# A new order for the main pipeline, alternating score matmuls, and a ternary decision by rounding

## The diff under test

It has four parts. The two ternary instructions become a scaling with an offset of 192, whose result is written as bf16 and so is rounded to a whole number, and a clip to 191..193; `pv0` gets one more matmul a half, with a constant matrix of -192, which takes the offset out of the sums. The scale is the reciprocal of an odd whole number, found from the threshold by three more small instructions. In `scores1` the twelve matmuls are issued so that even and odd heads (rows 0 to 63 and 64 to 127 of the array) and the PSUM banks take turns. And the lists of stages of all four engines are reordered.

```diff
@@ constants and tiles
+SHIFT = 192
+        minus16 = sb("minus16", [ROWS, ROWS], BF16)
-        below = [take(WIDE // 2, BF16, ROWS) for _ in range(2)]
+        shifted = [take(WIDE // 2, BF16, ROWS) for _ in range(2)]
+        upto = take(128)
+            v.memset(minus16[:, :], -float(SHIFT)).then_inc(sem("ident16"), 1)
@@ -502,11 +505,14 @@
                     pe.wait_ge(sem("signs"), 2 * t + half + 1)
                     at_least(pe, sem("h1"), 2 * t - 1 + half)
                     v = tile_of(v16, t)
+                    cols = lambda a: a.rearrange("p (b n) -> p b n", b=3)[:, :, 32 * half:32 * half + 32]
+                    pe.matmul(cols(bank[6 * half][0:ROWS, 0:DIM]), minus16[:, :], cols(v),
+                              start=True, stop=False)
                     for n in range(6):
                         head = 4 * (n % 3) + n // 3 + 2 * half
                         o = bank[6 * half][0:ROWS, head * D0:(head + 1) * D0]
                         mm = pe.matmul(o, signs[half][:, n * ROWS:(n + 1) * ROWS],
-                                       v[:, head * D0:(head + 1) * D0], start=True, stop=True)
+                                       v[:, head * D0:(head + 1) * D0], start=False, stop=(n == 5))
                     mm.then_inc(sem("pv0_mm"), 1)
                 return stage
 
@@ -644,17 +650,21 @@
                     return pe.matmul(bank[5 + n // 4][0:ROWS, (n % 4) * ROWS:(n % 4 + 1) * ROWS],
                                      qkT1[p:p + 64, j * ROWS:(j + 1) * ROWS],
                                      qkT1[p:p + 64, (6 + j) * ROWS:(7 + j) * ROWS],
-                                     start=False, stop=(n % 4 == 3))
+                                     start=False, stop=(n in (3, 7, 11)))
 
 
                 one(8)
+                one(4)
                 one(9).then_inc(sem("even_heads"), 1)
-                for n in range(8):
-                    mm = one(n)
-                    if n % 4 == 3:
-                        mm.then_inc(sem("scores1_mm"), 1)
+                one(5)
+                one(0)
+                one(6)
+                one(1)
+                one(7).then_inc(sem("scores1_mm"), 1)
+                one(2)
                 pe.wait_ge(sem("even_heads"), t + 1)
                 one(10)
+                one(3).then_inc(sem("scores1_mm"), 1)
                 one(11).then_inc(sem("scores1_mm"), 1)
 
             def ffn_out(t):
@@ -665,7 +675,7 @@
                 mm.then_inc(sem("ffn_out_mm"), 1)
 
             pipeline(pe, [(x2_turn, 2), (ffn_in, 1), (qk1, 2), (normed_turn, 5),
-                          (probs_turn, 3), (router_mm, 5), (yq_turn, 1), (scores1, 2),
+                          (probs_turn, 3), (router_mm, 5), (scores1, 2), (yq_turn, 1),
                           (gated_turn, 4), (ffn_out, 1), (pv1, 3), (project1, 4), (v1, 2),
                           (xq_turn, 0)], NT)
 
@@ -924,8 +934,8 @@
 
 
             act.preload_act_table_set("natural_log_exp_and_others")
-            pipeline(act, [(x2T_copy, 2), (dev_square, 4), (gate_sigmoid, 1), (log_var, 4),
-                          (y_square, 1), (qkT1_copy, 2), (scale_row, 5), (nT_copy, 5),
+            pipeline(act, [(x2T_copy, 2), (gate_sigmoid, 1), (scale_row, 5), (dev_square, 4),
+                          (y_square, 1), (qkT1_copy, 2), (nT_copy, 5), (log_var, 4),
                           (probsT_copy, 3), (yqT_copy, 1), (outT_copy, 4), (router_exp, 5),
                           (softmax_exp, 2), (vx_copy, 2), (xqT_copy, 0)], NT)
 
@@ -1084,18 +1095,22 @@
             link2(v.tensor_scalar(S_A, S_A, 1.0 / (CLIPS * HEADS * SEQ * SEQ), 1e-5, ALU.mult, ALU.add))
             link2(v.reciprocal(IGAIN, GAIN))
             link2(v.scalar_tensor_tensor(T_HI, S_A, 0.5, IGAIN, ALU.mult, ALU.mult))
-            link2(v.tensor_scalar(T_LO, T_HI, -1.0, None, ALU.mult))
+            link2(v.tensor_scalar(upto, C("lane"), T_HI, None, ALU.is_le))
+            link2(v.tensor_reduce(A_UNIT, upto, AX.X, ALU.add))
+            link2(v.tensor_scalar(A_UNIT, A_UNIT, 2.0, -1.0, ALU.mult, ALU.add))
+            link2(v.reciprocal(A_UNIT, A_UNIT))
             link2(v.tensor_tensor(FAC0, S_A, S_QKV[:, 2:3], ALU.mult))
 
             def thresholds(half):
                 def stage(t):
                     at_least(v, sem("pv0_mm"), 2 * t - 1 + half)
                     s = tile_of(scores0, t)[:, half * WIDE // 2:(half + 1) * WIDE // 2]
-                    v.tensor_scalar(below[half], s, T_LO[0:ROWS, :], None, ALU.is_lt)\
-                        .then_inc(sem("below"), 1)
-                    v.wait_ge(sem("below"), 2 * t + half + 1)
-                    v.scalar_tensor_tensor(signs[half], s, T_HI[0:ROWS, :], below[half], ALU.is_gt,
-                                           ALU.subtract).then_inc(sem("signs"), 1)
+                    at_least(v, sem("signs"), 2 * t - 1 + half)
+                    v.tensor_scalar(shifted[half], s, A_UNIT[0:ROWS, :], float(SHIFT), ALU.mult, ALU.add)\
+                        .then_inc(sem("shifted"), 1)
+                    v.wait_ge(sem("shifted"), 2 * t + half + 1)
+                    v.tensor_scalar(signs[half], shifted[half], SHIFT + 1.0, SHIFT - 1.0,
+                                    ALU.min, ALU.max).then_inc(sem("signs"), 1)
                 return stage
 
             def add_attn0(half):
@@ -1282,7 +1297,7 @@
 
             v.memset(row[:, :], 0.0).then_inc(sem("vx_ones"), 1)
             v.wait_ge(sem("vx_ones"), 2)
-            pipeline(v, [(variance, 4), (silu, 1), (quantise_y, 1), (gate_heads, 4),
+            pipeline(v, [(silu, 1), (variance, 4), (quantise_y, 1), (gate_heads, 4),
                           (router_max, 5), (quantise, 0), (hidden_scales, 0),
                           (router_prob, 5), (row_max, 2), (product, 3), (add_ffn_norm, 1),
                           (mean_heads, 3), (add_attn1_norm, 4)], NT)
@@ -1409,7 +1424,7 @@
                 g.tensor_tensor(dev3, dev3, ivar64[:, :].unsqueeze(1).to_broadcast([ROWS, HEADS, D1]),
                                 ALU.mult).then_inc(sem("scaled"), 1)
 
-            pipeline(g, [(scale_squares, 4), (powers("y", 28), 1), (powers("quant", 26), 0),
+            pipeline(g, [(powers("y", 28), 1), (scale_squares, 4), (powers("quant", 26), 0),
                           (powers("x2", 30), 1), (deviation, 3), (powers("h3", 32, 2), 4),
                           (residual, 4), (add_bias, 1)], NT)
```

More of the change, by code:

```diff
@@ L343, in build @@
         PART1, PART2 = scal[:, 12:15], scal[:, 15:18]
-        GAIN, INT_SUM, S_A, T_HI, T_LO, FAC0 = (scal[:, i:i + 1] for i in range(18, 24))
+        GAIN, INT_SUM, S_A, T_HI, A_UNIT, FAC0 = (scal[:, i:i + 1] for i in range(18, 24))
         R_W = scal[:, 24:27]
@@ L470, in qk_turn @@
                 if isinstance(t, int) and t == 0:
-                    pe.wait_ge(sem("ident16"), 5)
+                    pe.wait_ge(sem("ident16"), 6)
                 for c in range(6):
```

## The computation

```python
# layer 0, ternary attention (12 heads of 16)
attn = jnp.einsum('bhnd,bhmd->bhnm', q_q, k_q) * scale
attn = attn * q_s * k_s
attn_q, qk_s = _absmean_quant(attn)   # round(clip(attn / mean|attn|, -1, 1)): -1, 0 or 1
out = jnp.einsum('bhnm,bhmd->bhnd', attn_q, v_q)
# layer 1, softmax attention (12 heads of 64)
dots = jnp.einsum('bhid,bhjd->bhij', q, k) * SCALE
attn = jax.nn.softmax(dots, axis=-1)
product = jnp.einsum('bhij,bhjd->bhid', attn, v)
```

## The kernel as it stood

| what | value |
|---|---|
| median of 3 runs | 718.76 us (717.87 to 729.66) |
| profiled execution, its time | 717.03 us |
| span of its profile | 715.0 us |
| mean granted TensorE clock | 0.83 |
| busy: TensorE matmul, VectorE, ScalarE, GpSimd | 522.6, 419.7, 308.5, 157.1 us |
| threshold stage: first and last start of `pv0`'s matmuls (L508) | 108.4 and 148.7 us |
| score matmuls of layer 1 (L644, 64 rows), first and last start | 185.4 and 501.3 us |
| twelve expert matmuls of 64 rows that alternate halves (L723) | 0.94 us |

### Profiler output for the unedited kernel

The page is one execution under the profiler, slowest core; times in us unless marked ns, Lnnn a source line. Parts: engine busy times, 40 slices in busy tenths (PEclk is TensorE's granted clock), DMA queues, the critical chain, the costliest instruction groups (busy, mean ns, idle before and its releaser), DMA issues.

```text
span 715.0 us, 11748 instructions
## 1 busy us (share of the span) xinstructions
PE 522.6 (73%) x3642; PEld 445.4 (62%) x3643; DVE 419.7 (59%) x985; ACT 308.5 (43%) x690; POOL 157.1 (22%) x171
## 2 busy tenths in 40 slices
PE   5933335535988887977977977978764199999995
PEld 1422224524777776776776776777653188999994
DVE  3479979965467778778778778766553611111110
ACT  2644672013355555556546546445421134444440
POOL 1010000001003303313213213213221224444442
PEclk9975555555599999999999999999865589999998
DMA  8300000069200000000000000000000812200000
GB/s 219 107 1 0 0 0 0 0 245 428 121 1 1 1 14 1 13 13 0 13 13 0 13 8 5 13 5 11 14 13 14 293 53 75 58 26 3 0 0 0
DMA packets 8006, 32.05 MB, mean 45 GB/s; under 512 B 2747, under 2 KB 5361, under 8 KB 6766
## 3 DMA queue, kind: packets, MB, share of 16 engines
q1 hardware_dynamic: 4846, 27.62, 10.9%
q0 software_dynamic: 3136, 4.13, 2.1%
HBM read 31.14 MB, written 5.68 MB: 52 GB/s over the span
## 4 chain that ended last, share of the span: by engine, by line
PE 37%; DVE 24%; issue 20%; POOL 9%; ACT 3%; DMA 3%; DVEq 1%; POOLq 0%; SPq 0%; ACTq 0%
PE bank L734 7%; PE bank L718 5%; POOL small L1373 4%; PE bank L723 3%; PE bank L508 3%; POOL heads_mem L1409 3%; POOL heads_mem L1403 3%; DVE var L1228 2%; PE bank L591 2%; PE bank L532 2%; PE bank L451 2%; DMA w_mem<-rows_dram,slot_i 2%; PE bank L644 2%; DVE mean L1221 2%; ACT big L751 1%
## 5 line engine op out<-in xcount | busy, mean ns | idle before, releaser
L751 ACT ACTIVATE big<-bank 96x250 f32<-96x250 f32 (+8 forms) x223 | 106.4, 515 | 177.0 <-PE bank L542 46.8
L1373 POOL TENSOR_TENSOR small<-small,cst 125x1 f32<-125x1 f32 (+1 forms) x52 | 31.9, 614 | 336.1 <-DVE small L1129 166.4
L532 PEld LDWEIGHTS bank<-big,w_mem 96*128 96x128 f32 x624 | 76.6, 203 | 2.7 <-ACT big L751 1.3
L532 PE MATMUL bank<-big,w_mem 96*128 96x125 f32 x624 | 76.8, 287 | 1.0 <-ACT big L751 1.0
L1360 DVE SCALAR_TENSOR_TENSOR w_mem<-bank,w_mem 128x192 f32<-128x192 f32 x28 | 11.7, 418 | 105.0 <-PE bank L734 105.0
L734 PE MATMUL bank<-big,w_mem 128*128 x336 | 61.8, 335 | 0.0
L920 ACT ACTIVATE big<-bank,nmax 125x125 f32<-125x125 f32 x156 | 41.2, 397 | 37.8 <-DVE nmax L1202 37.8
L953 ACT ACTIVATE w_mem<-bank 128x384 f32<-128x384 f32 x56 | 24.4, 488 | 74.3 <-PE bank L723 74.2
L734 PEld LDWEIGHTS bank<-big,w_mem 128*128 128x128 f32 x336 | 53.9, 190 | 3.3
L1427 POOL DMA_INDIRECT w_mem<-rows_dram,slot_i x28 | 28.8, 1030 | 76.9 <-DVE w_mem L1360 64.8
L591 PE MATMUL bank<-big 125*125 125x65 f32 x312 | 38.7, 284 | 9.1 <-ACT big L751 9.1
(11 more groups left out here) (247 smaller groups left out, 1037.6 us busy)
## 6 DMA issues: line engine op xcount, KB each, us to landing
big<-in_experts SPq DMA_DIRECT2D x8, 2304.0 KB, 15.9
rows_dram<-row SPq DMA_DIRECT2D x13, 219.7 KB
w_mem<-in_w_qkv SPq DMA_DIRECT2D x1, 1728.0 KB, 14.7
big<-in_w_in SPq DMA_DIRECT2D x1, 768.0 KB, 7.7
big<-in_frames SPq DMA_DIRECT2D x4, 156.2 KB
cst<-in_consts SPq DMA_DIRECT2D x1, 597.5 KB, 5.1
wo<-in_w_out SPq DMA_DIRECT2D x1, 576.0 KB, 15.3
w_mem<-rows_dram,slot_i POOLq DMA_INDIRECT x28, 2.1
```

The source lines that it names most:

```text
L532: mm = pe.matmul(bank[5 + j // 4][:, (j % 4) * ROWS:(j % 4 + 1) * ROWS], w1[:, c, j * 128:(j + 1) * 128], x2T[:, c, :], start=(c == 0), st ...
L751: return act.activation(out_, in_, ACT.Copy)
L1373: g.tensor_tensor(small[0:ROWS, a + n:a + 2 * n], small[0:ROWS, a:a + n], C("minus_half", ROWS)[:, 0:n], ALU.pow)\
```

## Timing with the edit

The edit saved 2.8% of the run time.

| | before | after |
|---|---|---|
| median | 717.94 us (715.88 to 729.66, 5 runs) | 699.15 us (695.18 to 706.46, 5 runs) |
| ratio, 95% interval | | 0.9722 (0.968 to 0.9765) |
| profiled execution, its time and span | 717.03, 715.0 us | 706.46, 704.4 us |
| matmuls of `pv0` (six a half), first and last start | 108.4, 148.7 us | 109.7, 140.4 us |
| main pipeline: first, fifth and last of 13 `ffn_in` | 155.0, 243.2, 462.1 us | 146.7, 239.6, 448.1 us |

A forecast was written before the change was run, and what follows sets the result against it. VectorE was taken to bound the threshold stage before the change, TensorE after it, and VectorE's chain the changed main pipeline's step. The sum was 718.8 - 12 - 23 + 1, so 685 us, 80% range 670 to 702 us.

The forecast's parts named there:

- 12 us from the threshold stage: Threshold stage: 26 halves fall from 1.55 to 1.10 us each, giving 12 us.
- 23 us from the main pipeline: Main pipeline: 2.1 us a step over eight full steps and ten partly filled ones worth three, 23 us.
- 1 us for small instructions: Ahead of the threshold stage: three added one-column instructions cost under 1 us, entered in the sum as 1 us.
- VectorE's 1.00 us instruction would be replaced by one as short as its neighbour: Threshold stage: both new instructions have the form of the 0.41 us one, so VectorE drops 0.59 us a half.
- the new bound: Threshold stage: TensorE with a seventh matmul of about 0.16 us takes over as bound near 1.10 us a half.
- TensorE's wait of 3.31 us for the scaled row would vanish: Main pipeline step: with scaling and silu put first, TensorE's 3.31 us wait for ScalarE's scaled row should vanish.
- VectorE's chain would stop the step near 25 us: Main pipeline: VectorE, busy about 21 us plus small waits, stops the 27.3 us step near 25 us.
- I count 2.1 us a step: Main pipeline: each full step gets 2.1 us shorter, from 27.3 us.
- The partly filled steps: Main pipeline: ten partly filled steps count as three full ones, at 2.1 us each.
- The way to the other side: Main pipeline: reordered engines wait in new places, step stays 27.3 us, total 707 us; within 2% had chance 0.11.
- The alternating scores: Main pipeline: 24 score matmuls go from 2.55 to near 1.9 us, helping only where TensorE is last.

## Review

### Why the prediction was right in its range, and wrong in two of its terms

The prediction was 685 us with a range of 670 to 702 us, by 12 us from the threshold stage, 23 us from the main pipeline and 1 us for small instructions. The median is 699.15 us: faster by 19 us instead of 34. It lies within the range, 3 us from its slow end, and owes that to the width of the range: the pipeline gave less than half of its term, and not in the way that was said.

**The threshold stage gave about 10 us instead of 12.** That VectorE's 1.00 us instruction would be replaced by one as short as its neighbour was right: the new one takes 0.36 us. The step that failed is the new bound: I held that TensorE with its seventh matmul would take over at 1.10 us a half. It needs about 1.0 us a half but stands 0.49 us a tile waiting for VectorE's addition. A tile takes 2.43 us, 1.21 us a half. VectorE has 1.98 us of work a tile and an idle time once a tile. With its wait for TensorE moved behind the first instruction, a tile still took 2.35 us, with VectorE idle 0.37 us once a tile, and TensorE idle still. The first ternary instructions of the halves follow each other by 1.57 us before and by 1.19 us now, in the mean of the stage, so the term is 26 x (1.57 - 1.19) = 10 us. The first matmuls of the next stage start 8.3 us earlier, as the small instructions take 0.8 us of it and the threshold's computation began 1.1 us later in this profile.

**The three small instructions** were counted at under 1 us. From the threshold's computation to the first ternary instruction it is 1.42 us instead of 0.58, so 0.8 us: right.

**The main pipeline gave about 10 us instead of 23.** With the four lists in their old order the kernel took 710.77 us, beside 696.70 for the changed one in the same comparison; by their ratios to the kernel before, 0.9867 and 0.9717, the new order is worth 11 us. A later comparison, in which the changed kernel took 702.72 us (0.9788), would make it 6 us. With the old ternary decision put back, the new order and the alternating scores gave 7 us (0.9896). That TensorE's wait of 3.31 us for the scaled row would vanish was right; TensorE now goes on there without a stop. That VectorE's chain would stop the step near 25 us held for the short steps: they take 24.5 or 24.9 us, and for 16 us of such a step the chain of work that ended last lies on VectorE. The step that failed is "I count 2.1 us a step". Every second or third step took about 29 us, because TensorE's granted clock fell to 0.50 for some 10 us, over the probability-value product and the projection. The eight full steps have a mean of 26.1 us against 27.4, so the term was 1.3 us, 10 us over the eight. The partly filled steps, which I counted as worth another 6 us, gave nothing: in the profile of the changed kernel those that fill the pipeline took 92.9 us instead of 88.1, those that empty it 93.2 instead of 91.1. In the kernel with the old order the filling took 95.0 us, so the new order isn't to blame for it; it differs with the clock from one profile to the next (in the third step of the filling the clock was 1.00 before and 0.74 in the changed kernel's profile, and the step took 26.3 us instead of 20.6). I had the mean clock of 0.93 before me and did not ask where in the old step it was low, nor what the new order would do to it. The way to the other side that the prediction named, new waits as the gated heads come later, came half true: TensorE waits 1.40 us for them in a step where it had not waited before, but the steps did not stay at 27.3 us.

**The main cause of the outcome.** Of some 20 us, 8 to 9 come from VectorE's shorter ternary decision and the rest, 11 us by the first comparison and 6 by the second, from the new order; the alternation adds none to it. That the new order gives this and not twice as much, and that it gives anything worth naming, is the clock's doing. Fifteen useless transposes a step, put into two waits of 1.40 and 0.71 us of the changed kernel, kept the clock at 1.00 in all full steps, made them 24.4 to 24.9 us, and took the time from 702.72 to 689.93 us in the same comparison. Twenty-four of them in the 3.31 us wait of the old order took that kernel from 710.77 to 690.15 us (two comparisons, ratios 0.9867 and 0.9647), though the wait for ScalarE stayed. So with the clock kept up, the old order and the new one differ little: 0.9647 (0.9607 to 0.9688) and 0.9604 (0.9572 to 0.9637) of the time before, intervals that overlap. The old order's full steps are then 25.2 us in the mean, and 24.7 us in the six of eight in which the clock did not fall; the new order's are 24.9 us. The wait of 3.3 us that the new order took away cost what it did through the clock that fell in it, in every step. The new order does not avoid such stretches: in the kernel before the mean granted clock of the eight full steps is 0.94 and their mean 27.4 us, in the changed kernel 0.93 and 26.1 us. It pays less for them: 1.2 us a step over its 24.9 us, where the old order paid 2.7 us over its 24.7. (With the old order put back alone it was 0.89 and 27.1 us.) Why it pays less was not shown. My forecast had the right sign for that term by the wrong mechanism.

**The alternating scores** were said to help only where TensorE is last. The 24 matmuls went from 2.55 to 1.57 us, more than the 0.65 us that I allowed. With the old sequence put back alone the kernel took 696.86 us, the changed one 696.70: the saving turned into a longer wait for the gated heads (1.40 instead of 0.42 us). In the trace of the kernel before, most of the 24 start 0.11 us after the one before; in the changed kernel they start in pairs, 0.01 us apart, a pair every 0.11 us. The Trainium skill, page "TensorE: Matmul & The Clock Gate", section "Part 3: Packing small matmuls — row/col tiling", tells of several small matmuls that run at the same time in different parts of the array; the pairs here agree.

The Trainium skill, on the same page in "A second HAM failure mode: psum-queue depth-cycling", tells of a kernel whose clock swings between its two levels through frequent short idle times between groups of matmuls. This trace agrees: no idle time of the step was longer than 1.40 us, and the clock fell.

What stays open: with the old ternary decision put back the kernel was slower by 13 us than the changed kernel in one comparison and by 8 us against another, and only 8 us are seen in the profiles. The changed kernel's own median was 696.70 us in the one and 702.72 us in the other, with no cause shown. What the new order is worth is no better known than that. The four lists were not put back one by one, and the alternation was not tried alone.

### What to carry to other kernels

Before pricing a wait of TensorE, look at the granted clock in the windows behind it: the cost may be the slow matmuls that follow and not the wait, and matmuls of no use put into the wait tell the two apart. A reordering that takes the longest wait away and leaves several short ones can still lose the clock, at another place and for longer. A wait seen on a round trip between two engines is not its price either, as another idle time may lie right beneath it.

### What the runs showed of the hardware that I had not expected

- The clock fell behind 9 us in which TensorE was busy 6.6 us, with waits of 0.54, 1.40 and 0.71 us, and it then stayed at 0.50 until the end of a stretch of 10.4 us, although TensorE was busy for 10.0 us of them. With the old sequence of the score matmuls it fell in a step that had no wait longer than 0.97 us up to the fall. After the 3.31 us wait of the old order it came back after 3.1 us in the kernel before, and after 5.0 us once the scores alternated.
- Six of the old order's eight full steps kept their 27.3 us to a tenth when 0.97 us of score time was taken out of them: the low stretch grew by 1.9 us, so that the matmuls between the wait and the scores took 0.96 us more.
- VectorE's scaling of y (L1190, 125 x 512) takes 1.66 us in the changed kernel's steps and took 0.49 us before. It now runs beside GpSimd's product of 1.81 us and ends right behind it, on the chain that ends last in a short step. VectorE's timeline, then GpSimd's:

```profile
382.00 1.66 DVE L1190 TENSOR_SCALAR big<-big,small 125x512 f32<-125x512 f32 x1
```

and

```profile
381.56 1.81 POOL L1424 TENSOR_TENSOR heads_mem<-heads_mem,ivar 125x768 f32<-125x768 f32 x1 [1.44 <-DVE ivar L1246]
```

  Before it was silu's product that did so (1.85 instead of 0.69 us, and 0.69 to 1.12 us now), so this cost mostly moved. The Trainium skill, page "SBUF — State Buffer", section "SBUF: two separate sides", says that VectorE and GpSimd share a pair of ports which, for a VectorE instruction in a two-port mode or with two inputs in SBUF, one of them holds for its whole instruction while the other stands. The ends agree with that: 383.66 us and 383.37 us.
